# Spectral convolution: row spectra with even w in partitions 0 to 63 and odd w in 64 to 127, and the odd part's product as two 64x64 blocks

**Profile.** How to read it: one execution, slowest core, us unless ns; L and a number is a source line. 1 busy time by engine, 2 the same in 40 slices (tenths; PEclk the granted TensorE clock), 3 DMA queues, 4 the chain that set the end, 5 groups by cost and what they waited for, 6 DMA issues and landing times.

```text
span 529.1 us, 12883 instructions
## 1 busy us (share of the span) xinstructions
PE 446.8 (84%) x4992; PEld 391.5 (74%) x4992; DVE 374.5 (71%) x673; ACT 377.7 (71%) x994; POOL 301.2 (57%) x313
## 2 busy tenths in 40 slices
PE   0789999999999999999999999957858889888750
PEld 0678888878888888878888888756757778777740
DVE  3647696696696796786886963627367899887880
ACT  1789888878888788787798788493837788776200
POOL 3266967967868769669669668980413553240000
PEclk9999999999999999999999999986969999998975
DMA  8910474765765756756647747646599899999967
GB/s 351 435 46 0 133 261 100 271 224 130 264 213 161 260 175 197 256 147 226 256 100 272 262 102 273 252 112 244 182 429 370 276 278 347 287 257 263 262 146 159
DMA packets 10188, 118.75 MB, mean 224 GB/s; under 512 B 2832, under 2 KB 2832, under 8 KB 2960
## 3 DMA queue, kind: packets, MB, share of 16 engines
q1 hardware_dynamic: 10128, 117.93, 68.0%
HBM read 67.58 MB, written 50.33 MB: 223 GB/s over the span
## 4 chain that ended last, share of the span: by engine, by line
PE 51%; DVE 21%; ACT 14%; issue 5%; DMA 4%; SPq 2%; POOL 1%; DVEq 0%; ACTq 0%
DVE work L454 10%; PE bank L570 9%; PE bank L583 8%; ACT work L405 7%; PE bank L556 5%; PE bank L655 5%; PE bank L630 5%; PE bank L601 5%; PE bank L602 4%; PE bank L632 4%; PE bank L644 3%; ACT bd L387 3%; DVE work L528 3%; SPq L249 2%; DMA ubuf<-low_rows 2%
## 5 line engine op out<-in xcount | busy, mean ns | idle before, releaser
L454 DVE TENSOR_TENSOR work<-bank,work 128x512 f32<-128x512 f32 x128 | 140.7, 1169 | 49.1 <-PE bank L556 48.9
L405 ACT ACTIVATE work<-bank,mb 128x128 f32<-128x128 f32 x512 | 158.2, 491 | 19.8 <-PE bank L570 17.9
L570 PEld LDWEIGHTS bank<-const,bd 128*128 128x128 f32 x1024 | 127.5, 194 | 17.8 <-issue 15.9
L570 PE MATMUL bank<-const,bd 128*128 128x128 f32 x1024 | 134.8, 278 | 2.8 <-ACT work L405 2.8
L441 ACT ACTIVATE bd<-spec 32x256 f32<-32x256 f32 x256 | 106.2, 415 | 42.7 <-PE bank L632 39.2
L364 POOL TENSOR_TENSOR ubuf<-work,mb 128x512 f32<-128x512 f32 x64 | 82.4, 1288 | 44.0 <-issue 40.8
L317 POOL TENSOR_SCALAR bd<-work 128x512 f32<-128x512 f32 x64 | 74.8, 1169 | 32.7 <-PE bank L570 27.1
L460 DVE BATCH_NORM_STATS2 mb<-work 128x6 f32<-128x256 f32 x256 | 87.3, 435 | 8.4 <-DMA work<-x_in_dram 8.4
L556 PE MATMUL bank<-const,ubuf 128*128 128x128 f32 x512 | 80.3, 290 | 14.6 <-DVE work L454 12.2
L556 PEld LDWEIGHTS bank<-const,ubuf 128*128 128x128 f32 x512 | 66.2, 196 | 26.6 <-issue 26.5
L365 POOL TENSOR_TENSOR ubuf<-work,mb 128x512 f32<-128x512 f32 x64 | 82.5, 1289 | 0.0
(11 more groups left out here) (47 smaller groups left out, 512.1 us busy)
## 6 DMA issues: line engine op xcount, KB each, us to landing
work<-x_in_dram SPq DMA_DIRECT2D x16, 2048.0 KB
out_dram<-work SPq DMA_DIRECT2D x16, 1024.0 KB, 5.4
low_rows<-work SPq DMA_DIRECT2D x128, 128.0 KB
work<-w_dram SPq DMA_DIRECT2D x8, 2048.0 KB, 8.3
work<-low_rows SPq DMA_DIRECT2D x5, 2048.0 KB, 13.3
out_dram<-work SPq DMA_DIRECT2D x40, 256.0 KB, 5.0
ubuf<-low_rows SPq DMA_DIRECT2D x3, 2048.0 KB, 11.5
out_dram<-ubuf SPq DMA_DIRECT2D x24, 256.0 KB, 6.1
```

Of the source, the lines that this page charges most:

```text
L405: last = nc.scalar.activation(F[:, 1:FW, ch], a_bank[g % 2][:, c * H:(c + 1) * H], ACT.Copy, scale=rstd[:, par * C + ch:par * C + ch + 1])
L454: nc.vector.tensor_tensor(rows, t_bank[m % 2][:, :].rearrange("p (c w) -> p c w", w=W), rows, ALU.add).then_inc(added, 1)
L570: last = nc.tensor.matmul(a_bank[g % 2][:, c * H:(c + 1) * H], XC[g % NXC][:, c, :], along_h, start=True, stop=True)
```

**Timings so far.**

| | before |
|---|---|
| measured time, median of three | 537.16 us |
| profiled execution, its own time | 530.87 us |
| its span | 529.1 us |
| TensorE matmul busy | 446.8 us (84%) |
| ScalarE busy | 377.7 us (71%) |
| VectorE busy | 374.5 us (71%) |
| GpSimd busy | 301.2 us (57%) |
| `hilbert` products (L583), busy | 66.7 us in 128 records |
| TensorE busy from 100 to 160 us | 57.26 of 60.00 us, granted clock 1.00 |

**Computes.**

```python
def conv(x, w1, w2):                      # x: (16, 128, 128, 32), NHWC
    xc = jnp.transpose(x, (0, 3, 1, 2))
    scale = jnp.sqrt(H * W)
    ft = jnp.fft.rfft2(xc, axes=(-2, -1)) / scale
    ft = ft.at[:, :, :32, :32].set(einsum('bctq,dctq->bdtq', ft[:, :, :32, :32], w1c))
    ft = ft.at[:, :, -32:, :32].set(einsum('bctq,dctq->bdtq', ft[:, :, -32:, :32], w2c))
    out = jnp.fft.irfft(ft, n=W, axis=-1) * scale   # along w only
    return jnp.transpose(out, (0, 2, 3, 1))

# _gn: each (image, channel) plane normalized by its own mean and variance
x = x + conv(_gn(x), w1, w2)
```

**Change tried.** The tables are reordered so that their rows for w come with even w first and odd w behind. The gathers write `XC` in that order, so `F`, `U` and `t_bank` hold w by parity; VectorE's additions read and write the image with w split in (w, t). The entries of `hilbert` between two w of the same parity are zero, so its product is issued as two products of 64 rows and 64 columns of the array, even w to the outputs of odd w and back, both over 512 columns and into the same bank. ScalarE waits for both.

```diff
+WP = W // 2
@@ constants()
+    by_parity = np.concatenate([w[0::2], w[1::2]])
+    hilbert = hilbert[np.ix_(by_parity, by_parity)]
+    cos_both, sin_both = cos_both[by_parity], sin_both[by_parity]
@@ views
-        XC = [bd[:, XC_AT + i * CG * W:XC_AT + (i + 1) * CG * W].rearrange("p (c w) -> p c w", c=CG) for i in range(NXC)]
+        xc_ring = [bd[:, XC_AT + i * CG * W:XC_AT + (i + 1) * CG * W] for i in range(NXC)]
+        XC = [v.rearrange("p (c w) -> p c w", c=CG) for v in xc_ring]
+        XCp = [v.rearrange("p (c t w) -> p c t w", c=CG, t=2) for v in xc_ring]
+        Xctw = [v.rearrange("p (w t c) -> p c t w", c=C, t=2) for v in X]
@@ GpSimd's gather
-                nc.gpsimd.tensor_scalar(XC[g % NXC], Xcw[b % XS][:, g * CG:(g + 1) * CG, :], 1.0, 1.0, ALU.mult,
+                nc.gpsimd.tensor_scalar(XCp[g % NXC], Xctw[b % XS][:, g * CG:(g + 1) * CG], 1.0, 1.0, ALU.mult,
                                         ALU.mult).then_inc(xc_ready[0], 1)
@@ ScalarE's gather
-                nc.scalar.activation(XC[to % NXC], Xcw[b % XS][:, to * CG:(to + 1) * CG, :],
+                nc.scalar.activation(XCp[to % NXC], Xctw[b % XS][:, to * CG:(to + 1) * CG],
                                      ACT.Copy).then_inc(xc_ready[1], 1)
@@ ScalarE's copy of the odd part
-                        act.wait_ge(g_done, NQ * br + g + 1)
+                        act.wait_ge(g_done, 2 * (NQ * br + g + 1))
@@ VectorE's addition
-                    rows = Xcw[b % XS][:, m * CG:(m + 1) * CG, :]
+                    rows = Xctw[b % XS][:, m * CG:(m + 1) * CG]
                     dve.wait_ge(t_done, NG * b + m + 1)
-                    nc.vector.tensor_tensor(rows, t_bank[m % 2][:, :].rearrange("p (c w) -> p c w", w=W), rows,
+                    nc.vector.tensor_tensor(rows, t_bank[m % 2][:, :].rearrange("p (c t w) -> p c t w", c=CG, t=2), rows,
                                             ALU.add).then_inc(added, 1)
@@ TensorE
-                        nc.tensor.matmul(g_bank[:, :], hilbert, F[:, 0:NS, g * CQ:(g + 1) * CQ], start=True,
-                                         stop=True).then_inc(g_done, 1)
+                        for take, give in ((slice(0, WP), slice(WP, W)), (slice(WP, W), slice(0, WP))):
+                            nc.tensor.matmul(g_bank[give, :], hilbert[take, give],
+                                             F[take, 0:NS, g * CQ:(g + 1) * CQ], start=True,
+                                             stop=True).then_inc(g_done, 1)
```

**Estimate beforehand.** TensorE was taken to set most of the end in the steady part. Per product 0.43 + 0.18 = 0.61 us, times 48, gave 29 us more, to 566 us, 8 times in 10 between 549 and 588.

**Outcome.** Change in run time: +3.1%.

The changed kernel takes 549.33 us (median of four, 547.53 to 554.47) against 535.54 us for the kernel before: ratio 1.0309, 95% interval 1.0256 to 1.0362. It is slower by 3.1%, about 16.5 us by this ratio; the two medians lie 13.8 us apart, at the lower end of the interval. The profiled executions have spans of 529.1 us before and 549.1 us after. TensorE's granted clock was 1.00 from 40 to 320 us in both, so the clock has no part in the difference there.

What follows compares the result with a forecast made beforehand.

Steps and rivals of the forecast that it cites:

- No streaming is saved: Odd-part products: each block still moves 512 columns in two records, so two blocks gain nothing even with perfect overlap.
- A lone pair of blocks takes three units of 0.43 us: Odd-part product: first record, two together, last record, so 1.29 us instead of 0.86, 0.43 more per product.
- strongest way to the other side: TensorE's queue starts both blocks' first records together and idle stretches swallow the change of shape: about 538 us.
- The change of shape costs 0.18 us: Around each pair of blocks on TensorE: 0.09 us going in and as much estimated coming out.
- 48 of the 64 products count: Three of an image's four odd-part products are on the chain; the fourth falls where ScalarE and VectorE lead.
- The strided access is put at zero: Gathers and VectorE's additions keep element counts and get one more dimension: zero cost, with some risk upward.

**Why the prediction was right, and where a step failed.**

The direction was right, and so was the reason that nothing is gained. The measured 549.33 us lies inside the range of 549 to 588, but only just, and the forecast of 29 us more was about twice the measured 13.8 (by the medians) to 16.5 (by the ratio). The largest term of the sum was wrong, and the second, which is the main cause, was too small. The two errors have opposite signs, 0.43 us too much and 0.16 too little for each product, so that the range held is in part luck.

**No streaming is saved: right.** The prediction held that both blocks still stream all 512 columns in two records, so that half the multiplications brings nothing. With one block left out altogether the kernel took 550.23 us, with both 549.33; and issuing both a second time added 0.86 us to each product, just what the full product takes.

**A lone pair of blocks takes three units of 0.43 us: wrong.** The prediction took it that the second record of one block and the first of the next start together, so that a pair between full products takes 1.29 us instead of 0.86. This was the largest term, 0.43 of 0.61 us for each product. The four records start two by two, at 202.38 and 202.85 us, and the pair takes 1.00 us with its change of shape, the same as one block alone. With one block left out, its own two records start 0.48 us apart, so those that start together are the first records of both blocks.

The rows it was read from, small products of the final stage, do show the other order: at 454.97 and 454.98 us records of two different products start together, one tile a record ahead of the other. But that run started out of step. These lines of the kernel before stand ahead of it:

```profile
451.79 0.34 PE L630 MATMUL bank<-work,bd 128*64 128x64 f32 x4
...
452.43 0.22 PE L632 MATMUL bank<-work,bd 128*64 128x64 f32 x1
453.81 0.27 PE L632 MATMUL bank<-work,bd 128*64 128x64 f32 x2 [1.17 <-issue]
```

One record starts alone at 452.43, then nothing for over a microsecond, and the tiles go on one record apart. Right behind full products, where the pair of blocks stands too, the same trace has them in step, with two records at the first start:

```profile
451.48 0.38 PE L644 MATMUL bank<-const,mb 128*128 128x128 f32 x2
451.79 0.28 PE L630 MATMUL bank<-work,bd 128*64 128x64 f32 x2
```

The prediction named this order, as its strongest way to the other side, but let it end at about 538 us, since it took the idle stretches to swallow the change of shape. They swallowed little of it.

**The change of shape costs 0.18 us: right in kind, too small.** It is the main cause of the measured outcome: the change of the array's shape, from full products to blocks and back, makes the kernel slower. Around each product in blocks the chain is 0.34 us longer: 1.00 us instead of 0.86 for the product, and 1.09 instead of 0.89 for the eight full records behind it. The estimate had 0.09 going in and as much coming out, and both are there, at 0.10 each in the starts. It missed that the first weights are not loaded ahead across the change: the kernel before loads the next group's 0.43 us before their first product, the changed one only together with it, and that group is 0.11 us longer; 0.04 more lies between the first records of the blocks and their second. Both prices stood in the chain of the kernel before, in the final stage, where groups of 64 rows (L655) and of 64 columns (L630, L632) take turns:

```profile
455.31 1.09 PE bank L655 x16
456.40 0.27 PE bank L630 x4
456.67 0.12 PE bank L632 x4
...
458.42 1.99 PE bank L655 x32
```

Twice 1.09 less 1.99 is 0.19 us for the change into L655, and 0.27 less 0.12 is 0.15 for the change out of it: 0.34 together. The prediction took the distance between two starts, which holds the pause alone and not the uncovered load, and put the same 0.09 us for the other end. That the change of shape does it, and neither the 64 rows nor two row halves that write one bank, was shown by a kernel in the old order of w, whose full 128x128 product was merely issued as two halves of 64 columns: 553.32 us, with the same 1.01 and 1.09 us. The Trainium skill, TensorEngine Tiling (Array Packing), section Key Properties, says that a change of the tiling mode drains TensorE, while different tiles work in parallel. The traces agree with both, at 0.34 us for a change there and back, and 1.00 us for one block or two.

**48 of the 64 products count: too few.** The prediction left out the fourth product of an image, as it lay beside a stretch led by ScalarE. As TensorE became later, it took over most of that stretch too, and ScalarE's share of the chain fell from 14% to 4%. With the order of w by parity and one full product, the median step of one image (from one start of GpSimd's centring to the next) is 20.26 us, with the blocks 21.53. That is 1.27 us, where four times 0.34 would be 1.36 and three times 1.02. The kernel before has 20.37; so of the shortfall of its step against 1.36 (1.16 us measured), 0.11 is what the order of w gave, with its shorter additions, and 0.09 is left for idle time that was used up. That 48 x 0.34 = 16.3 us comes near the 16.5 us of the measured ratio is therefore a coincidence: the blocks cost 19.4 us of the stage, and the order of w gave back 1.8.

**The strided access is put at zero: right within the error.** With the parity order kept and one full product put back, the kernel took 532.55 us (ratio to the kernel before 0.9951, interval 0.9901 to 1.0000). Between this kernel and the changed one only the form of the product differs, and the row spectra end at 340.7 and 360.1 us: 19.4 us, or 0.30 us for each of 64 products. With every other product in blocks they end 10.2 us later than with none. VectorE's additions even became a little shorter, 1127 ns instead of 1172, and this stage ended 1.8 us earlier than in the kernel before; GpSimd's gathers became longer, 1199 ns instead of 1173.

**What to carry to other kernels.**

Leaving out the zeros of a stationary matrix saved nothing here: each block still moved all 512 columns, and one block took as long as two. Whether blocks that share out the columns among themselves would win was not run. A few small products between full ones pay for the change of shape on both sides, here 0.34 us each time, and only once for two pairs in a row; so put products of one shape together, or leave them full. When two records of a trace overlap, ask which two, and how their run began, before the pattern is carried over to a place with other neighbours. To price a change of shape, take the time of the whole group behind it against a group without one, not the distance between two starts.

**What the runs showed of the hardware that was not expected.**

- Two 64x64 blocks in different row and column halves, issued one behind the other with two records each, run at once from their first records: 1.00 us for both, 1.00 for one.
- The cost of a change of shape there and back did not depend on the small shape: for the product and the eight full records behind it, 64 rows by 64 columns gave 1.00 and 1.09 us, 128 rows by 64 columns 1.01 and 1.09.
- Across a change of shape no weights were loaded ahead: 203.38 us for the load and 203.38 for its product, where the kernel before has 214.26 and 214.69.
- Two blocks from different row halves wrote different partitions of one bank of PSUM at the same time, with no added cost. The Trainium skill, TensorEngine Tiling (Array Packing), section Gotcha 1: PSUM Pressure, says that different row tiles can't access one bank at the same time. For this pair of blocks the measurement differs: a second pair took 0.86 us, and half as long again or double would have shown.
- Additions whose image side steps over every other w in runs of 64 took 1127 ns against 1172 ns in runs of 128. Why was not tried.
